# Adjacency loads of 2 MB and 1.75 MB in a ring of four slots, on 8 cores

## The diff under test

A row load takes four groups of 128 nodes in place of two (a batch is one load of 2 MB, with 16 KB per partition), a column load half a tile in place of a quarter (1.75 MB, 14 KB per partition). The ring has four slots of 16 KB per partition in place of seven of 8 KB. Column loads follow every fourth batch. The last tile has eight parts as before, with the same lengths. The sums and counts that ScalarE copies from PSUM lie in the x ring in place of buffers of their own. The finishes between the column counts are regrouped for two loads per tile.

```diff
@@ -34,7 +34,7 @@
 GROUPS = N // P
 BATCH = 4
 BATCHES = GROUPS // BATCH
-ROW_GROUPS = 2
+ROW_GROUPS = 4
 ROW_CHUNKS = GROUPS // ROW_GROUPS
 TILES = R // P
 OWN_BATCHES = TILES // BATCH
@@ -45,17 +45,17 @@
 H_SCALE = 2.0 ** 10
 ONE_FP8 = 0x3C
 
-DEG_CHUNK = OTHERS // 4
-
-DEG_PARTS = [[DEG_CHUNK] * 4] * (TILES - 1) + [[DEG_CHUNK] + [1536, 1216, 896, 640, 480, 352, 256]]
+DEG_CHUNK = OTHERS // 2
+
+DEG_PARTS = [[DEG_CHUNK] * 2] * (TILES - 1) + [[1792, 1536, 1216, 896, 640, 480, 352, 256]]
 assert all(sum(parts) == OTHERS for parts in DEG_PARTS)
 SUMS = 1 + max(len(parts) for parts in DEG_PARTS)
 
 X_SLOTS = 3
-SLOTS = 7
+SLOTS = 4
 SLOT = max(ROW_GROUPS * R, DEG_CHUNK)
 H_BATCHES = 8
-DEG_AFTER = range(1, BATCHES, 2)
+DEG_AFTER = range(3, BATCHES, 4)
 
 
 def load_order():
@@ -112,8 +112,8 @@
         w_sb = sb("w_sb", [P, FH, F], FP32)
         b_pad = sb("b_pad", [P, F], FP32)
         ones = sb("ones", [P, P], FP16)
-        z_sb = sb("z_sb", [P, FH, R], FP32)
-        count_sb = sb("count_sb", [P, R], FP32)
+        z_sb = x_ring[:, 0:FH, :, :].rearrange("p h g f -> p h (g f)")
+        count_sb = x_ring[:, FH, :, :].rearrange("p g f -> p (g f)")
         stats = sb("stats", [P, 2, BATCH, 6], FP32)
         mv = sb("mv", [P, GROUPS, 2], FP32)
         veps = sb("veps", [P, GROUPS], FP32)
@@ -383,12 +383,9 @@
             last = TILES - 1
             behind = {
                 (last - 2, 0): [(add_degrees, 0, last - 2)],
-                (last - 2, 1): [(invert_degrees, 0, last - 2)],
-                (last - 2, 2): [(finish, 0)],
-                (last - 2, 3): [(finish, 1), (finish, 2)],
+                (last - 2, 1): [(invert_degrees, 0, last - 2), (finish, 0), (finish, 1), (finish, 2)],
                 (last - 1, 0): [(finish, 3), (finish, 4), (add_degrees, last - 2, last - 1)],
-                (last - 1, 1): [(invert_degrees, last - 2, last - 1)],
-                (last - 1, 2): [(finish, 5)],
+                (last - 1, 1): [(invert_degrees, last - 2, last - 1), (finish, 5)],
                 (last, 0): [(add_degrees, last - 1, last)],
                 (last, 1): [(invert_degrees, last - 1, last)],
             }
@@ -402,10 +399,9 @@
                 more = batch + 1 < BATCHES
                 if more:
                     statistics(batch + 1)
-                make_mask(2 * batch)
                 if more:
                     inverse_variance(batch + 1)
-                make_mask(2 * batch + 1)
+                make_mask(batch)
                 if more:
                     newton(batch + 1)
                 if batch in DEG_AFTER:
```

## The computation

```python
h = jnp.maximum(_layernorm(x, axis=-1), 0.0)
A = (adj != 0).astype(x.dtype)
hidden = h @ W + b
deg = jnp.sum(A, axis=0)
return x + A @ hidden / deg[:, None]
```

## Where the time went without the edit

| what | value |
|---|---|
| time, median of 3 | 231.26 us |
| profiled execution, span of its slowest core (core 5) | 226.8 us |
| spans of all cores | 224.7 to 226.8 us |
| VectorE busy | 166.4 us (73%) |
| TensorE busy | 155.1 us (68%) |
| HBM read, mean rate over the span | 71.57 MB, 320 GB/s |
| chain of waits: adj_ring<-rows, adj_ring<-cols | 42%, 28% of the span |

### Its profile

One profiled execution on the slowest core, in us unless ns is written; L12 is line 12 of the kernel. 1 busy time (PEld: TensorE's weight loads), 2 busy tenths in 40 slices (PEclk: granted clock), 3 DMA queues, 4 the chain that ended last, 5 costly groups with the idle time before them and its releaser, 6 DMA issues.

```text
span 226.8 us, 2498 instructions; the slowest of 8 cores (224.7 to 226.8 us)
## 1 busy us (share of the span) xinstructions
PE 155.1 (68%) x688; PEld 73.1 (32%) x688; DVE 166.4 (73%) x344; ACT 66.1 (29%) x119; POOL 37.2 (16%) x23
## 2 busy tenths in 40 slices
PE   0027999999999999999799699899959600000000
PEld 0002444444444443444344244344348500000000
DVE  0379888877876685587876569747587777799785
ACT  0274446353562551515325053250040000000000
POOL 1012530330303313043032122303000000000000
PEclk9999999999999999999999999999979975555555
DMA  5999999999999999999999999999999999999981
GB/s 127 285 329 349 320 318 370 315 337 331 334 340 335 327 333 337 338 305 350 358 319 329 351 326 343 338 325 330 338 332 343 331 339 341 346 338 336 331 296 62
DMA packets 13327, 72.77 MB, mean 321 GB/s; under 512 B 1409, under 2 KB 2818, under 8 KB 9218
## 3 DMA queue, kind: packets, MB, share of 16 engines
q1 hardware_dynamic: 13168, 72.36, 95.5%
q10 hardware_dynamic: 146, 0.26, 0.5%
HBM read 71.57 MB, written 1.05 MB: 320 GB/s over the span
## 4 chain that ended last, share of the span: by engine, by line
DMA 70%; issue 12%; DVE 11%; ACT 4%; SPq 1%; DVEq 1%; ACTq 0%
DMA adj_ring<-rows 42%; DMA adj_ring<-cols 28%; ACT h_full L249 4%; DVE flags L353 3%; DVE veps L316 2%; DVE newt L324 1%; DVE mask L339 1%; SPq L201 1%; DVE x_own L378 1%; DVE mv L313 1%; DVE stats L306 1%; DVE rstd L329 0%; DVE newt L327 0%; SPq L208 0%; DVE shift L332 0%
## 5 line engine op out<-in xcount | busy, mean ns | idle before, releaser
L353 DVE TENSOR_SCALAR_CACHE_REDUCE flags<-adj_ring 128x1792 uint8<-128x1792 f32 (+7 forms) x36 | 64.8, 1810 | 15.7 <-DMA adj_ring<-cols 15.0
L448 PE MATMUL ps_z<-mask,h_hi 128*128 128x512 fp8e5 x256 | 67.4, 387 | 1.2 <-POOL h_lo L230 1.2
L448 PE MATMUL ps_z<-mask,h_lo 128*128 128x512 fp8e5 x256 | 67.0, 385 | 0.0
L339 DVE TENSOR_SCALAR mask<-adj_ring 128x2048 uint8<-128x2048 f32 x32 | 46.3, 1447 | 23.9 <-DMA adj_ring<-rows 23.8
L230 POOL TENSOR_TENSOR h_lo<-h_full,h_hi 128x1024 f16<-128x1024 f32 x16 | 36.4, 2276 | 117.3 <-ACT h_hi L260 117.3
L437 PE MATMUL ps_count<-mask,ones 128*128 128x512 fp8e5 x128 | 33.7, 386 | 19.8 <-DVE mask L339 19.8
L249 ACT ACTIVATE h_full<-x_ring,shift,rstd 128x256 f32<-128x256 f32 x56 | 29.1, 590 | 24.1 <-DVE shift L332 24.1
L448 PEld LDWEIGHTS ps_z<-mask,h_hi 128*128 128x128 f16 x256 | 25.2, 99 | 33.2 <-issue 4.3
L448 PEld LDWEIGHTS ps_z<-mask,h_lo 128*128 128x128 f16 x256 | 25.4, 99 | 31.5 <-issue 2.2
L437 PEld LDWEIGHTS ps_count<-mask,ones 128*128 128x128 f16 x128 | 12.3, 98 | 35.9 <-issue 22.2
L306 DVE BATCH_NORM_STATS2 stats<-x_ring 128x6 f32<-128x256 f32 x56 | 19.6, 413 | 0.0
(11 more groups left out here) (25 smaller groups left out, 41.5 us busy)
## 6 DMA issues: line engine op xcount, KB each, us to landing
adj_ring<-rows SPq DMA_DIRECT2D x32, 1024.0 KB, 21.5
adj_ring<-cols SPq DMA_DIRECT2D x29, 896.0 KB, 17.3
x_ring<-x SPq DMA_DIRECT2D x14, 512.0 KB, 17.2
x_own<-x SPq DMA_DIRECT2D x2, 512.0 KB, 7.2
adj_ring<-cols SPq DMA_DIRECT2D x1, 768.0 KB, 16.4
out<-x_own SPq DMA_DIRECT2D x1, 768.0 KB, 6.5
adj_ring<-cols SPq DMA_DIRECT2D x1, 608.0 KB, 15.3
adj_ring<-cols SPq DMA_DIRECT2D x1, 448.0 KB, 13.4
```

The costliest lines, as they stand in the source:

```text
L339: nc.vector.tensor_scalar(mask[:, g:g + ROW_GROUPS, :].rearrange("p g r -> p (g r)"), adj_ring[:, n % SLOTS, 0:ROW_GROUPS * R], 0.0, float ...
L353: nc.vector.tensor_scalar(flags[:, i % 2, 0:length], adj_ring[:, n % SLOTS, 0:length], 0.0, None, ALU.not_equal, ALU.add, accum_out=deg_pa ...
L448: last = nc.tensor.matmul(ps_z[fh][ih][:, :], h_part[:, h_slot(g), fh * P:(fh + 1) * P], moving(g, ih), start=(g == 0 and h_part is h_hi), ...
```

## A guess before measuring

Transfers were taken to bound the kernel, with the tail on the path to the end. Tail costs of 1.1, 0.5 and 0.3 us (sum 1.9 us), less about 1 us given back, led to 232.1 us, range 229.0 to 234.3.

## Measured

New time over old: 1.0118, so slower.

| | before | changed |
|---|---|---|
| time, median of 4 runs | 231.43 us | 233.9 us |
| range of the runs | 231.17 to 231.89 us | 232.87 to 235.41 us |
| ratio to before | | 1.0118, 95% interval 1.0085 to 1.0151 |
| profiled execution, span of its slowest core | 226.8 us (core 5) | 232.0 us (core 7); its time 233.58 us |
| HBM, mean over the span | 320 GB/s | 313 GB/s |

The kernel became 2.5 us slower (233.9 - 231.43).

The account below looks back on a forecast made before the run.

Parts of the forecast that it names:

- The whole count: Tail: 3584 columns before the last tile counted at once, about 4.0 us against 2.02; 1536 part starts 1.1 us later.
- The late parts: Tail: with four slots the last part is loaded only after the 896 part is counted, about 0.5 us late.
- The large store: End: the 768 KB store moves behind the last load; its 6.5 us could reach the end, 0.3 us allowed.
- About 1 us given back: Whole stream of loads: half as many ends of transfers may win back about 1 us.
- The stream: Middle of the loads: same rate with longer runs, little gain expected; about two loads queued, so no starving.
- The strongest way to a faster kernel: Loads: longer runs and 38 loads for 68 raise the rate 2%, 4.3 us; with the tail 228.9 us; faster 0.30.

## Looking back

### Why the prediction was right, and where its sum was off

The forecast was 232.1 us, slower by 0.8 us than the 231.26 us known then, between 229.0 and 234.3; the time was 233.9 us, slower by 2.5 than 231.43. Direction and place were right, one size was too small and two terms came to nothing. That the time fell into the range, 0.4 us below its upper end, owes much to the range's width.

**The main cause.** The kernel before waits for its transfers up to the last parts, and the change makes the end of that stream worse: VectorE counts the last full-size load of 3584 columns whole, and with a ring of four slots the last small parts are issued too late, so over the last 17 us the DMA engines are only 60 to 70% busy and VectorE waits for the parts: 1.31 us on the slowest core, where before it did not wait there. With the last tile but one in four loads again and the last ten loads in memory where they wait for no slot, and the coarse rows, most of the coarse columns and the ring of four kept, the kernel took 228.8 us, 1.0009 times the kernel before (0.9994 to 1.0024), where the changed kernel on the same chip took 231.55 us, 1.0137 times. What stays open is a smaller part. With coarse loads the cores end further apart: the slowest is 1.9 to 2.4 us above the mean of the eight, where the kernel before has 1.1 to 1.25 us. About 0.6 us of this is still there with the tail put back, made up for by a mean that is 0.4 us lower, and its cause is not shown.

**The whole count** was priced at 1.1 us: 4.0 us for 3584 columns in place of 2.02 us for the last quarter, and a reciprocal and a finish of 0.5 us behind it, less what VectorE had idled. The traces show plus 1.04 us up to the 1536 part on the slowest cores and 1.07 us in the mean of the eight. Holding the third quarter's count back in the kernel before, until the fourth quarter had landed too, cost 0.54% (0.21 to 0.88), about 1.2 us. Right.

**The late parts** were priced at 0.5 us, and this is the term that was mis-sized: it measured 1.2 to 1.5 us. The forecast said that only the last part comes late, after the 1.7 us that a small transfer takes. By that 1.7 us it would not have been late at all: between the end of the 896 count and the last part lie the counts of 640, 480 and 352 columns (0.81, 0.65 and 0.52 us, 2.0 us in all). So the 0.5 us does not follow from its reason.

The 1.7 us belonged to 128 KB stores at the very end, when little else moved. The loads here took longer: the 480 part, issued when the 1536 part's count was over (222.58), landed after 3.3 us and was used at 226.11; the 352 part, issued at about 224.0, landed after 3.5 us and was used at 227.70; the 256 part landed after 2.9 us. In a ring of four, three counts lie between the issue of a part and its turn. For the 480 part they take 3.1 us (222.57 to 225.71), for the 352 and 256 parts 2.5 and 2.0 us by their durations. So the loads lag: here VectorE waits 0.39 us for the 480 part and 0.92 us for the 352 part, and does not run the parts without a gap, as was said.

The traces show plus 1.48 us on the slowest cores and 1.23 us in the mean of the eight. Issuing the last four parts of the kernel before as late as in a ring of four cost 0.65% (0.41 to 0.89), about 1.5 us; and giving the last four parts of the changed kernel a buffer of their own left a ratio of 1.0062, where the change has 1.0118 and 1.0137 in two other sets of runs. Why these loads took longer than the stores (reads in place of writes, or what moved beside them) no run separates.

That 1.04 and 1.48 us meet the 2.5 us measured exactly is partly chance: on the slowest core of the changed kernel's second trace the same two stretches are 1.04 and 2.82 us longer than before, with a measured loss of 2.8 us (231.55 - 228.73). The means over the eight cores, 2.30 and 2.53 us in the two traces, are the better measure.

**The large store** that moves behind the last load was given 0.3 us. It took 4.4 us in place of 6.5 and landed with the last finish; from the end of that to the end of the span are 2.05 us, where before had 2.08 us. At the end it cost nothing; whether it slowed the last two parts, which landed beside it, no run shows.

**About 1 us given back** by half as many ends of transfers did not show in the time: with the tail put back, the kernel with fewer and larger loads through most of the stream is not faster than the kernel before. Its mean over the cores is 0.4 us lower, which may hold some of it. The sum was thus 1.9 - 1.0 where the time says 2.5 - 0.

**The stream** was said to run at the same level with longer runs, and not to starve in the middle. That holds: 337 GB/s from 150 to 200 us in both, and the DMA engines 90% busy or more in every slice from the second to the 37th. The strongest way to a faster kernel, a rate 2% higher, was not there. That the cores would end further apart was not thought of.

### What to carry to other kernels

A ring's depth is counted in loads, not in bytes: with fewer and larger slots the steady stream may lose nothing, while a tail of small parts has only as many in flight as there are slots. Follow, for each of the last loads, which count frees its slot, and compare the work queued in between with the time from issue to landing of a load of that size in that stretch, not of a store elsewhere. Look at the spans of all cores as well as at the slowest: a change that leaves the mean alone can still spread them. Buffers that are dead by then (masks, activations) can hold the last parts, and the wait goes away.

### What the runs showed of the hardware that had not been expected

- Small loads of 128 to 240 KB, issued at the end when only a few small loads were under way, took 2.3 to 3.5 us to land over the eight cores of one execution and 2.4 to 4.2 us in another, where the 128 KB stores took 1.7 to 2.2 us.
- One count of 3584 columns took 3.89 us, two of 1792 columns 2 x 2.02 us: there is little fixed cost to win back by larger counts.
- Cores of one execution drift apart in the stream: the last 3584 count of the changed kernel began between 209.65 and 214.28 us on the eight cores in one execution and between 209.0 and 211.6 us in another; the count of the last quarter before began between 209.4 and 211.6 us. Over all timed runs the slowest core's span lies 1.1 to 1.25 us above the mean of the eight before, and 2.1 to 2.4 us changed.
